# A state-space scan with its decay factors in PSUM, one scan for two sequences

## What was changed

Four edits in `mamba`.

1. The decay tile in SBUF (four buffers) goes. ScalarE writes exp(dt * A[n]) into PSUM banks 6 and 7, alternately by round; so decay(q) waits for the scan of round q - 2 instead of q - 4. The zeros at the first token of each sequence (columns 0 and 164 of both banks) are written once, by VectorE, when ScalarE has read the banks' earlier contents (`low_ready`); ScalarE waits for these before the loop (`first_ready`). ScalarE never overwrites them.
2. One scan runs over all 328 columns of a group. The zero decay at column 164 cuts the first sequence's state off. Its first input is the PSUM bank, its second the drive in SBUF. The counts of `scanned` are halved accordingly.
3. The banks for B become two (2 and 3) and those for C two (4 and 5), and TensorE's list issues product_b two rounds ahead in place of three.
4. GpSimd's memset of the decay tile goes.

```diff
--- before.py
+++ after.py
@@ -662,7 +662,6 @@
         bc_parts = sb("bc_parts", [96, GROUPS, COLS], BF16)
         bc_rest = sb("bc_rest", [96, GROUPS, COLS])
         bc_mid = sb("bc_mid", [96, GROUPS, COLS], BF16)
-        decay = sb("decay", [DI, 4, G, SEQ])
         spread_b = sb("spread_b", [DI, 3, COLS])
         drive = sb("drive", [DI, 3, G, SEQ])
         state = sb("state", [DI, 3, G, SEQ])
@@ -681,16 +680,15 @@
             sem, ("b_ps", "c_ps", "decay_ready", "drive_ready", "scanned", "prod_ready", "y_sum"))
         y_ready, mix_ps, mixed, y_turned, yT_ready, fc1_ps, hid_ready, fc2_ps, ffn_ready = map(
             sem, ("y_ready", "mix_ps", "mixed", "y_turned", "yT_ready", "fc1_ps", "hid_ready", "fc2_ps", "ffn_ready"))
-        zero_ready, tanh_ready, xt_ready, dtx_ready, b_ready = map(
-            sem, ("zero_ready", "tanh_ready", "xt_ready", "dtx_ready", "b_ready"))
+        zero_ready, tanh_ready, xt_ready, dtx_ready, b_ready, first_ready = map(
+            sem, ("zero_ready", "tanh_ready", "xt_ready", "dtx_ready", "b_ready", "first_ready"))
         block = ctx.enter_context(nc.Block())
         ps = w.psum
 
         @block.gpsimd
         def _(pool):
             pool.memset(xi_pad[:, :, :, 0:DCONV - 1], 0.0).then_inc(zero_ready, 1)
-            pool.memset(decay[:, :, :, 0:1], 0.0).then_inc(zero_ready, 1)
-            pool.wait_ge(zero_ready, 2)
+            pool.wait_ge(zero_ready, 1)
             def norm_roots(i):
                 roots(pool, w, [sums[:, g * U:(g + 1) * U] for g in range(GROUPS)], var_ready, rstd_ready, i * GROUPS)
 
@@ -699,7 +697,7 @@
                 pool.wait_ge(dtx_ready, q % GROUPS + 1 if q < GROUPS else GROUPS)
                 pool.wait_ge(b_ready, q + 1)
                 if q >= 3:
-                    pool.wait_ge(scanned, G * (q - 2))
+                    pool.wait_ge(scanned, q - 2)
                 pool.tensor_tensor(drive[:, q % 3, :, :].rearrange("p b t -> p (b t)"), spread_b[:, q % 3, :],
                                    dtx[:, q % GROUPS, :], ALU.mult).then_inc(drive_ready, 1)
             norm_roots(1)
@@ -727,26 +725,26 @@
                           ).then_inc(dt_ps, 1)
 
             def product_b(q):
-                if q >= 3:
-                    pe.wait_ge(b_ready, q - 2)
-                pe.matmul(ps[2 + q % 3][:, 0:COLS], w.sel_bc[:, q // GROUPS, :], bc_parts[:, q % GROUPS, :],
+                if q >= 2:
+                    pe.wait_ge(b_ready, q - 1)
+                pe.matmul(ps[2 + q % 2][:, 0:COLS], w.sel_bc[:, q // GROUPS, :], bc_parts[:, q % GROUPS, :],
                           start=True, stop=True).then_inc(b_ps, 1)
 
             def product_c(q):
-                if q >= 3:
-                    pe.wait_ge(prod_ready, q - 2)
-                pe.matmul(ps[5 + q % 3][:, 0:COLS], w.sel_bc[:, NST + q // GROUPS, :], bc_parts[:, q % GROUPS, :],
+                if q >= 2:
+                    pe.wait_ge(prod_ready, q - 1)
+                pe.matmul(ps[4 + q % 2][:, 0:COLS], w.sel_bc[:, NST + q // GROUPS, :], bc_parts[:, q % GROUPS, :],
                           start=True, stop=True).then_inc(c_ps, 1)
 
             pe.wait_ge(parts_ready, GROUPS)
             pe.wait_ge(gate_ready, GROUPS)
             pe.wait_ge(soft_ready, 2 * GROUPS)
-            for q in range(3):
+            for q in range(2):
                 product_b(q)
             product_c(0)
             for t in range(Q + 2):
-                if t + 3 < Q:
-                    product_b(t + 3)
+                if t + 2 < Q:
+                    product_b(t + 2)
                 if t + 1 < Q:
                     product_c(t + 1)
                 if t >= 2:
@@ -809,19 +807,19 @@
             for g in range(GROUPS):
                 wait_back(a_step, act, GROUPS - 1 - g)
                 act.activation(expo[:, g, :], expo[:, g, :], ACT.Ln, bias=1.0).then_inc(soft_ready, 1)
-            act.wait_ge(zero_ready, 2)
+            act.wait_ge(first_ready, 2)
             for q in range(Q):
                 n, g = q // GROUPS, q % GROUPS
                 if q < GROUPS:
                     act.wait_ge(dt_ready, g + 1)
-                if q >= 4:
-                    act.wait_ge(scanned, G * (q - 3))
-                act.activation(decay[:, q % 4, :, 1:], dt[:, g, :].rearrange("p (b t) -> p b t", b=G)[:, :, 1:],
+                if q >= 2:
+                    act.wait_ge(scanned, q - 1)
+                act.activation(ps[6 + q % 2][:, 0:COLS].rearrange("p (b t) -> p b t", b=G)[:, :, 1:], dt[:, g, :].rearrange("p (b t) -> p b t", b=G)[:, :, 1:],
                                ACT.Exp, scale=w.A[:, n:n + 1]).then_inc(decay_ready, 1)
                 act.wait_ge(b_ps, q + 1)
                 if q >= 3:
                     act.wait_ge(drive_ready, q - 2)
-                act.activation(spread_b[:, q % 3, :], ps[2 + q % 3][:, 0:COLS], ACT.Copy).then_inc(b_ready, 1)
+                act.activation(spread_b[:, q % 3, :], ps[2 + q % 2][:, 0:COLS], ACT.Copy).then_inc(b_ready, 1)
             for g in range(GROUPS):
                 act.wait_ge(y_turned, g + 1)
                 act.activation(w.xT[0:D, g, :], ps[4 + g][0:D, 0:COLS], ACT.Copy).then_inc(yT_ready, 1)
@@ -893,6 +891,9 @@
                 dve.tensor_copy(bc_parts[32:64, g, :], bc_mid[32:64, g, :])
                 dve.tensor_tensor(bc_parts[64:96, g, :], bc_rest[64:96, g, :], bc_mid[64:96, g, :], ALU.subtract
                                   ).then_inc(parts_ready, 1)
+            dve.wait_ge(low_ready, GROUPS)
+            for i in range(2):
+                dve.memset(ps[6 + i][:, 0:COLS:SEQ], 0.0).then_inc(first_ready, 1)
             dve.wait_ge(soft_ready, 2 * GROUPS)
             for g in range(GROUPS):
                 dve.tensor_tensor(dt[:, g, :], expo[:, g, :], rest[:, g, :], ALU.add).then_inc(dt_ready, 1)
@@ -906,16 +907,16 @@
                     dve.wait_ge(drive_ready, s + 1)
                     if s >= 3:
                         dve.wait_ge(prod_ready, s - 2)
-                    for b in range(G):
-                        dve.tensor_tensor_scan(state[:, s % 3, b, :], decay[:, s % 4, b, :], drive[:, s % 3, b, :],
-                                               0.0, ALU.mult, ALU.add).then_inc(scanned, 1)
+                    dve.tensor_tensor_scan(state[:, s % 3, :, :].rearrange("p b t -> p (b t)"), ps[6 + s % 2][:, 0:COLS],
+                                           drive[:, s % 3, :, :].rearrange("p b t -> p (b t)"), 0.0, ALU.mult, ALU.add
+                                           ).then_inc(scanned, 1)
                 if q >= 2:
                     s = q - 2
-                    dve.wait_ge(scanned, G * (s + 1))
+                    dve.wait_ge(scanned, s + 1)
                     dve.wait_ge(c_ps, s + 1)
                     if s >= 3:
                         dve.wait_ge(y_sum, s - 2)
-                    dve.tensor_tensor(prod[:, s % 3, :], ps[5 + s % 3][:, 0:COLS],
+                    dve.tensor_tensor(prod[:, s % 3, :], ps[4 + s % 2][:, 0:COLS],
                                       state[:, s % 3, :, :].rearrange("p b t -> p (b t)"), ALU.mult
                                       ).then_inc(prod_ready, 1)
             for g in range(GROUPS):
```

## The program it belongs to

```python
xi, z = split(x @ in_proj_w.T + in_proj_b)           # 128 channels each
xi = silu(causal_conv4(xi) + conv_b)
dt, Bs, Cs = split(xi @ x_proj_w.T, [16, 32])        # 16 columns each
dt = softplus(dt @ dt_proj_w.T + dt_proj_b)
dA  = exp(dt[..., None] * -exp(A_log))               # the decay
dBu = dt[..., None] * Bs[:, :, None, :] * xi[..., None]   # the drive
def step(h, inp):                                    # over the 164 tokens
    a, bu, c = inp
    h = a * h + bu                                   # h starts at zero
    return h, einsum('bdn,bn->bd', h, c)
y = scan(step, zeros, (dA, dBu, Cs)) + xi * D_ssm
return (y * silu(z)) @ out_proj_w.T + out_proj_b
```

## Baseline

| | |
|---|---|
| median of 3 runs | 1701.41 us (1700.09 to 1701.67) |
| the profiled execution | 1695.63 us, span from first to last instruction 1693.9 us |
| mean granted TensorE clock | 0.696 of full |
| the scan line L910 (VectorE) | 128 instructions, 93.5 us busy |
| drive L703 (GpSimd) | 64 instructions, 56.5 us busy |
| decay L819 and spread_b L824 (ScalarE) | 64 instructions each, 36.2 and 27.3 us busy |
| prod L918 (VectorE) | 64 instructions, 29.8 us busy |
| first and last scan | 111.4 and 975.9 us |

### One profiled run, no edit

The page is one execution under the profiler, slowest core; times in us unless marked ns, Lnnn a source line. Parts: engine busy times, 40 slices in busy tenths (PEclk is TensorE's granted clock), DMA queues, the critical chain, the costliest instruction groups (busy, mean ns, idle before and its releaser), DMA issues. The chain is left out here.

```text
span 1693.9 us, 19367 instructions
## 1 busy us (share of the span) xinstructions
PE 1028.9 (61%) x6896; PEld 712.1 (42%) x6896; DVE 988.7 (58%) x2121; ACT 487.6 (29%) x1056; POOL 409.5 (24%) x378
## 2 busy tenths in 40 slices
PE   6455478674467875361755557867546788526176
PEld 3222336453245562151642233655434547215074
DVE  3469444475454628788546945447545461777854
ACT  0244112131132113436324411212213121442632
POOL 6024100102230004645202400010224000464420
PEclk9979577686585866555576967768758585755557
DMA  8100000000000000000000000000000000000000
GB/s 147 40 1 1 0 1 1 1 2 1 0 1 1 1 0 1 0 1 0 1 8 2 0 0 1 1 1 2 2 0 1 1 1 0 1 0 1 0 1 5
DMA packets 22615, 9.60 MB, mean 6 GB/s; under 512 B 20261, under 2 KB 21994, under 8 KB 22420
## 3 DMA queue, kind: packets, MB, share of 16 engines
q1 hardware_dynamic: 20980, 8.20, 2.5%
q0 software_dynamic: 1536, 0.12, 0.1%
HBM read 7.98 MB, written 0.34 MB: 5 GB/s over the span
## 5 line engine op out<-in xcount | busy, mean ns | idle before, releaser
L2409 PE MATMUL banks<-ident,attn_frac 82*82 82x82 f32 x256 | 41.5, 343 | 145.3 <-DVE attn_frac L2624 110.0
L609 PE MATMUL banks<-ident,xn 82*64 82x82 f32 x112 | 21.1, 344 | 173.8 <-DVE xn L585 173.8
L597 POOL TENSOR_TENSOR ffn_sums<-ffn_sums,neg_half 82x4 f32<-82x4 f32 (+1 forms) x36 | 50.8, 1426 | 210.0 <-DVE ffn_sums L582 210.0
L2409 PEld LDWEIGHTS banks<-ident,attn_frac 82*82 82x82 f32 x256 | 34.5, 189 | 153.4 <-DVE attn_frac L2624 135.4
L910 DVE TENSOR_TENSOR_SCAN state<-decay,drive 128x164 f32<-128x164 f32 x128 | 93.5, 770 | 1.8 <-POOL drive L703 1.8
L2343 POOL TENSOR_TENSOR attn_mag<-attn_mag,attn_low 82x656 f32<-82x656 f32 x32 | 58.5, 1828 | 145.3 <-DVE attn_low L2580 145.3
L609 PEld LDWEIGHTS banks<-ident,xn 82*64 82x64 f32 x112 | 12.8, 159 | 180.5 <-DVE xn L585 180.5
L703 POOL TENSOR_TENSOR drive<-spread_b,dtx 128x328 f32<-128x328 f32 x64 | 56.5, 886 | 94.6 <-DVE state L910 51.5
L2426 PE MATMUL banks<-attn_vals,attn_aT 82*82 82x64 f32 x512 | 78.2, 346 | 0.0
L2496 ACT ACTIVATE attn_z<-attn_z,attn_peak 82x164 f32<-82x164 f32 x128 | 53.4, 418 | 76.6 <-DVE attn_peak L2598 76.5
L2426 PEld LDWEIGHTS banks<-attn_vals,attn_aT 82*82 82x82 f32 x512 | 74.5, 261 | 1.9
(11 more groups left out here) (540 smaller groups left out, 2925.4 us busy)
## 6 DMA issues: line engine op xcount, KB each, us to landing
n_sel_bc<-c_sel_bc_dram SPq DMA_DIRECT2D x1, 1536.0 KB, 10.5
image<-x_dram SPq DMA_DIRECT2D x18, 48.0 KB, 2.7
n_w<-L_ffn_w_dram SPq DMA_DIRECT2D x2, 320.0 KB
f_Wd<-L_ffn_Wd_dram SPq DMA_DIRECT2D x2, 256.0 KB
f_W<-L_ffn_W_dram SPq DMA_DIRECT2D x2, 256.0 KB
n_sel_expert<-c_sel_expert_dram SPq DMA_DIRECT2D x1, 510.0 KB, 11.9
n_w<-L_ffn_w_dram SPq DMA_DIRECT2D x1, 340.0 KB
out_dram<-h SPq DMA_DIRECT2D x2, 164.0 KB
```

The lines of the kernel that those rows point to most:

```text
L597: pool.tensor_tensor(sums, sums, half, ALU.pow).then_inc(rstd_ready, 1)
L2409: last = pe.transpose(ps[4 + par][0:TP, (2 * c + t) * TP:(2 * c + t + 1) * TP], frac[:, i, par, c, t * TP:(t + 1) * TP], w.ident[0:TP, 0:TP])
```

## A guess before measuring

VectorE bound mamba's scan loop at 1.795 us a round; a four-engine chain would bind next at 1.435. Gains of 11.1 + 0.05 - 1.0 = 10.15 us a run, 20.3 in two, gave 1681.1 us median, range 1669 to 1694.

## On the chip

Faster: a run takes 1.4% less time than it did.

The changed kernel took 1678.2 us as the median of four runs (1672.94 to 1681.79), the kernel before 1701.11 in the same comparison: a ratio of 0.9864, 95% interval 0.9837 to 0.9891, that is 22.9 us less. 1681.1 had been forecast. The profiled execution took 1681.8 us, where 1675.3 had been forecast, with a span of 1680.2, only 13.7 us less than the span of before. Both differences have to be read from the trace.

What follows compares the result with a forecast made beforehand.

Steps and rivals of the forecast that it cites:

- The scan's first input goes to PSUM: Mamba's scan loop: scan and GpSimd's product no longer wait for each other, 0.61 us less of VectorE a round.
- One scan of 328: VectorE in the scan loop: one scan takes 0.81 us, 0.74 start to next start, against 0.79 for two.
- The trip over two rounds: Scan loop: scan, decay, spread_b, drive, next scan sum to 2.87 us for two rounds, 1.435 each; gain 11.1 a run.
- ScalarE writes to PSUM: ScalarE's decay in the scan loop: between 45 ns less and 45 more when written to PSUM; taken as 0.
- Cold rounds: First rounds of the scan loop, TensorE at half clock: product_b comes late, costing 1.0 us a run, ends 0 and 2.
- Sum: Both mamba runs: 11.1 + 0.05 - 1.0 = 10.15 us a run, 20.3 in two.
- the same 5.8 us: Whole program: the profiled execution lies 5.8 us below the median, as before the change; 1675.3 profiled, 1681.1 median.
- the ring: Scan loop: two decay buffers make scan(q-2), decay, spread_b, drive, scan(q) the limit, 1.435 us a round.
- 0.61 us of each round: Scan loop before: time lost in VectorE's two scans, 1.40 us where 0.79 would do, while GpSimd's product runs.
- the merge: Scan loop: one scan of 328 in place of two of 164 saves 0.05 us a round.
- the scan still excludes GpSimd's product: Rival in the scan loop: scan and drive alternate, 1.66 us a round, 1694 us in all; chance 0.06.

Runs made afterwards that it cites:

- e3: The changed kernel with ScalarE's spread_b lines put in front of its decay lines in each round; 1668.2 us, ratio 0.9821.
- e4: e3 with TensorE issuing product_b three rounds ahead in place of two, still two banks; 1658.8 us, ratio 0.9756.
- e2: The changed kernel with two scans of 164 columns a round again, both reading the decay from PSUM; 1674.6 us, ratio 0.9862.
- e1: The kernel before with one scan of 328 columns, decay left in SBUF with four buffers; 1673.8 us, ratio 0.9851.
- e5: e1 with one wait changed: GpSimd's drive(q) waits for scan(q-2) in place of scan(q-3); 1697.2 us, ratio 0.9986.
- e6: The kernel before with four drive buffers in place of three and drive(q) released by round q-3's first scan, not its second; 1680.1 us, ratio 0.9889.
- e8: e1 with two decay buffers in SBUF in place of four, so decay(q) waits for scan(q-2); 1691.3 us, ratio 0.9950.

## Review

### Why the prediction was right

The steps, by name:
- *The scan's first input goes to PSUM*: right, no scan was held up (829 to 842 ns).
- *One scan of 328*: 0.84 us, 0.81 had been taken; start to next start 0.74 to 0.76 for 0.74.
- *The trip over two rounds*: 2.87 us, as summed; the scan 0.03 longer, spread_b to drive 0.12 to 0.13 in place of 0.15. That ScalarE's decay was late next, not VectorE, was the step that set the time, and e3 and e4 show it: the same work in another order takes the rounds to 1.29 and 1.14. The scans came in pairs 1.14 apart as laid out, and VectorE's idle time was on GpSimd's drive.
- *ScalarE writes to PSUM*: 538 ns for 567, which changes nothing, since only the start of spread_b counts.
- *Cold rounds* (those at TensorE's half clock): scan(31) came 45.33 us behind scan(0) (110.48, 155.81), 45.2 had been laid out, and 45.75 in the second run. The odd scans ended up 1.15 us late and the even 0.55, for 1.0 and 0.5. The term was right in size and in part by luck: spread_b was to wait for product_b by 0.6 us in round 5 and by 1.0 in round 7, both at half clock. It waited 0.66 in round 5 and 0.33 in round 6, and the clock rose already at about 117.5 us. Another 0.36 came in front of scan(7), which started 0.45 behind the end of its drive (120.86, 121.31) instead of 0.09; no row shows why.

```profile
116.53 0.45 ACT L822 ACTIVATE spread_b<-banks 128x328 f32<-128x328 f32 x1 [0.59 <-PE banks L730]
...
117.60 0.30 PE L730 MATMUL banks<-bc_parts,sel_bc 96*128 96x328 bf16 x1
```

- *Sum*: 21.4 us less in mamba, 20.3 forecast. What lay outside the loop was not foreseen: 7.7 us given back in the profiled pair. Taking the same 5.8 us off for the profiled execution did not hold either: it lay 3.6 us above the median. The medians, 22.9 us apart, show no such loss.

Right in its number and in the ring that set it, the prediction gave only half of the reason for 0.61 us of each round. It said that two inputs in SBUF cost that time, and valued the merge at 0.05 us a round. That PSUM ends the hold-up is so (e2), but e1 shows the merge alone worth 0.42, and e5 and e6 show that with both inputs in SBUF the loss hung on the moment of GpSimd's release. The earlier trace rows had it in them: drive starts 0.14 us behind decay, which the same pair releases, and so when VectorE's pair has already ended. The rival "the scan still excludes GpSimd's product" was priced from such a queued drive at 1.66 a round, scan and drive in turn. e8 is the nearest case, with 1.60, but what sets it is the trip of two rounds with 0.33 us of queueing in it.

What stays open is the clock behind mamba. e2 kept 64.62 and 64.78 us in attn1, e1 66.22 and 66.19, e4 66.24 in one pass and 64.58 in the other. e5, whose loop is nearly as slow as that of before, had 64.83 and 66.20. So the loss follows none of the edits; what decides in which slice the clock falls these runs do not show. It may be part of why the four runs of the change lie 8.9 us apart, but only one of them has a trace.

### What to carry to other kernels

Where two engines exclude each other, ask when the second is woken. Already queued it put 0.68 us between two scans here (e1: 126.08 to 126.76); woken at the other's end it put its whole length and the wake-up there, 0.88 and 0.17. One count of a semaphore decided between them. When buffers are halved, write out the ring from a buffer's release back to its next use in the order of each engine's queue, and move what does not need the buffer to the front of it; here that was worth nearly as much again as the change (19.4 us after 22.9). Try each half of a change of two parts alone: here either did all.

### What the runs showed of the hardware

A scan of 328 elements takes 809 ns at least with both inputs in SBUF (e5 and e8; 824 in e1) and 827 to 842 with one in PSUM. One of 164 takes 471 to 501 from PSUM and 466 at least from SBUF. From the least values that is an estimate of 2.1 to 2.2 ns an element and 0.11 to 0.12 us fixed. A GpSimd product with SBUF inputs that queues behind a scan from SBUF holds the next scan up by 0.23 us past VectorE's own product (e1); started in the gap, as in e5, by 0.6 (1.43 - 0.82). Beside scans with one input in PSUM it holds up none. ScalarE's exp of 326 columns is 29 ns shorter into PSUM (538) than into SBUF (567).
